# The second layer's experts in plain fp32 matmuls, with whole weight chunks in a ring of 17

## The diff under test

The experts' products are single fp32 matmuls on the weights as they come from memory. The rounded and rest buffers are gone, and so are the instructions of ScalarE, GpSimd and VectorE that filled them. A chunk comes in one transfer of 384 KB. The ring has 17 places: 11 in a buffer of its own, asked for at the end of the first stage's transfers, and 6 in `fbuf`, asked for as before. A place is free again once the second product of its chunk is done. The hidden values have 4 buffers in place of 3.

```diff
-NR, N13, N2, NM = 6, 4, 3, 3
+N_OWN, N_LATE, NM = 11, 6, 4
+NR = N_OWN + N_LATE
...
+        ring = sb("ring", [P, N_OWN, 768])
+        late = fbuf[:].rearrange("p a b -> p (a b)").rearrange("p (n b) -> p n b", b=768)
...
+                def load_chunk(c):
                     if c >= NR:
-                        sp.wait_ge(s["f_2l"], c - NR + 1)
-                    sp.dma_start(raw2[:, c % NR], experts[c, :, 512:768]).then_inc(f_w2[c % NR], 16)
+                        sp.wait_ge(s["f_y"], c - NR + 1)
+                    sp.dma_start(chunk(c), experts[c]).then_inc(f_in[c % NR], 16)
...
+                for c in range(N_OWN):
+                    load_chunk(c)
                 for h in range(2):
                     sp.wait_ge(*at(h, "e_y", NE + 1))
-                for c in range(CH + AHEAD + 1):
-                    if c < CH:
-                        load_first(c)
-                    if c > AHEAD:
-                        load_second(c - AHEAD - 1)
+                for c in range(N_OWN, CH):
+                    load_chunk(c)
...
-                        pe.wait_ge(s["f_13l"], k + 1)
+                        pe.wait_ge(f_in[k % NR], 16 * (k // NR + 1))
                         if k == 0:
-                            pe.wait_ge(s["q_xh"], KC)
-                            pe.wait_ge(s["q_xl"], KC)
+                            pe.wait_ge(s["q_ta"], 1)
+                            pe.wait_ge(s["q_tv"], 1)
...
-                                last = split(FH[k % 4][:, n * HALF:(n + 1) * HALF],
-                                             (w13h[:, k % N13, w_at], w13l[:, k % N13, w_at]),
-                                             (XTh[:, kc, :], XTl[:, kc, :]), kc == 0, kc == KC - 1)
+                                last = mm(FH[k % 4][:, n * HALF:(n + 1) * HALF], chunk(k)[:, w_at], XT[0][:, kc, :],
+                                          start=(kc == 0), stop=(kc == KC - 1))
...
-                        pe.wait_ge(s["f_hl"], c + 1)
-                        pe.wait_ge(s["f_2l"], c + 1)
+                        pe.wait_ge(s["f_m"], c + 1)
...
-                            last = split(FY[e % 2][:, t * D:(t + 1) * D], (hmh[:, c % NM, toks], hml[:, c % NM, toks]),
-                                         (w2h[:, c % N2], w2l[:, c % N2]), hb == 0 and t == 0, hb == HB1 - 1)
+                            last = mm(FY[e % 2][:, t * D:(t + 1) * D], hmF[:, c % NM, toks], chunk(c)[:, 512:768],
+                                      start=(hb == 0 and t == 0), stop=(hb == HB1 - 1), skip_group_check=True)
...
-                    if k >= 1:
-                        rest_of_hidden(k - 1)
                     own.wait()
                     if k >= NM:
-                        v.wait_ge(s["f_hh"], k - NM + 1)
-                        v.wait_ge(s["f_hl"], k - NM + 1)
+                        v.wait_ge(s["f_y"], k - NM + 1)
                     V.tensor_tensor(hmF[:, k % NM, :], h13[:, HALF:S], hsF[:, k % 2, :], ALU.mult).then_inc(s["f_m"], 1)
-                    if k >= 1:
-                        rest_of_second(k - 1)
```

More of the change, by code:

```diff
@@ L55 @@
 CH = HB1 * (NE + 1)
-NR, N13, N2, NM = 6, 4, 3, 3
+N_OWN, N_LATE, NM = 11, 6, 4
+NR = N_OWN + N_LATE
 GATES_AT = 6
-AHEAD, BEHIND = 3, 3
+BEHIND = 3
 W_COLS = {"a_qk": 1024, "a_v": 512,
@@ L138 @@
 q_tp q_ta q_tv q_lg q_ls q_a q_e q_cmb
-q_xh q_xl f_13h f_13l f_2h f_2l f_h f_s f_m f_hh f_hl f_y f_ev ln5_ag ln5_ep ln5_rs f_ln f_out""".split()
+f_h f_s f_m f_y f_ev ln5_ag ln5_ep ln5_rs f_ln f_out""".split()
 def decoder(nc, x, ctx_in, mask, weights, rows, cols, consts, b2rows, ones, f0, experts, out, v_scr, o_scr, p_scr, n_scr):
@@ L198, in decoder @@
         hsF = r_out[0][:, 0:2 * HALF].rearrange("p (n s) -> p n s", n=2)
-        hmF = r_out[0][:, 2 * HALF:5 * HALF].rearrange("p (n s) -> p n s", n=NM)
+        hmF = r_out[0][:, 2 * HALF:6 * HALF].rearrange("p (n s) -> p n s", n=NM)
         ctok = r_qpos[1][0:SK, 0:D]
@@ L234, in decoder, with chunk @@
             base[name] = 0
-        f_w13 = [ctx.enter_context(nc.semaphore(f"f_w13_{i}")) for i in range(NR)]
-        f_w2 = [ctx.enter_context(nc.semaphore(f"f_w2_{i}")) for i in range(NR)]
+        f_in = [ctx.enter_context(nc.semaphore(f"f_in{i}")) for i in range(NR)]
+        def chunk(c):
+            n = c % NR
+            return ring[:, n] if n < N_OWN else late[:, n - N_OWN]
         def at(h, name, n=1):
@@ L276, in _ @@
             def _(sp):
-                def load_first(c):
+                def load_chunk(c):
                     if c >= NR:
[L280 to L284, removed]
-                        sp.wait_ge(s["f_2l"], c - NR + 1)
-                    sp.dma_start(raw2[:, c % NR], experts[c, :, 512:768]).then_inc(f_w2[c % NR], 16)
+                        sp.wait_ge(s["f_y"], c - NR + 1)
+                    sp.dma_start(chunk(c), experts[c]).then_inc(f_in[c % NR], 16)
                 def load_weights(first, end, done):
@@ L731, in _ @@
                                 w_at = slice((2 * n + kc) * P, (2 * n + kc + 1) * P)
-                                last = split(FH[k % 4][:, n * HALF:(n + 1) * HALF],
-                                             (w13h[:, k % N13, w_at], w13l[:, k % N13, w_at]),
-                                             (XTh[:, kc, :], XTl[:, kc, :]), kc == 0, kc == KC - 1)
+                                last = mm(FH[k % 4][:, n * HALF:(n + 1) * HALF], chunk(k)[:, w_at], XT[0][:, kc, :],
+                                          start=(kc == 0), stop=(kc == KC - 1))
                         last.then_inc(s["f_h"], 1)
                     if k == 0:
-                        pe.wait_ge(s["q_ta"], 1)
-                        pe.wait_ge(s["q_tv"], 1)
                         for t in range(HN):
@@ L868, in _ @@
                       accum_out=rsum[0][:, j:j + 1]).then_inc(s["d_ex"], 1)
[L870 to L884, removed]
                 act.wait_ge(s["xt4_ps"], 1)
@@ L896, in _ @@
                 act.wait_ge(s["q_tp"], 1)
-                A(XTh[:, 0, :], bank[0][:, 0:HALF], ACT.Copy).then_inc(s["q_xh"], 1)
                 A(XT[0][:, 0, :], bank[0][:, 0:HALF], ACT.Copy).then_inc(s["q_ta"], 1)
[L899 to L904, removed]
-                    if k >= 1:
[L907 to L911, removed]
+                for k in range(CH):
+                    act.wait_ge(s["f_h"], k + 1)
+                    if k >= 2:
+                        act.wait_ge(s["f_m"], k - 1)
+                    A(hsF[:, k % 2, :], bank[2 + k % 4][:, 0:HALF], ACT.Tanh, scale=0.5).then_inc(s["f_s"], 1)
                     if k == GATES_AT:
@@ L914, in _ @@
                         A(ga[0][:, 1, :, 0:1], ga[0][:, 0, :, 0:1], ACT.Exp).then_inc(s["q_e"], 1)
-                    if k < CH - AHEAD:
-                        split_first(k + AHEAD)
-                    if k >= 1:
-                        split_second(k - 1)
             @block.gpsimd
@@ L972, in _ @@
                     .then_inc(s["x1_bias"], 1)
[L975 to L981, removed]
                 rsqrt(4)
-                for c in range(AHEAD, CH):
-                    rest_of_first(c)
                 rsqrt(5)
@@ L1384, in _ @@
                 v.wait_ge(s["q_tp"], 1)
[L1386 to L1391, removed]
                 V.tensor_copy(XT[0][:, 1, :], bank[1][:, 0:HALF]).then_inc(s["q_tv"], 1)
@@ L1433, in evacuate @@
                     last.then_inc(s["f_ev"], 1)
[L1435 to L1445, removed]
                 gate = gates()
@@ L1465, in _ @@
                         evacuate((k - BEHIND) // HB1 - 1)
-                rest_of_hidden(CH - 1)
-                rest_of_second(CH - 1)
                 evacuate(NE)
```

## The computation

```python
def _L1_ffn_ref(x, w_router, w1, w3, w2, sw1, sw3, sw2):   # x: 256 features, hidden 512, 8 experts, top 2
    probs = jax.nn.softmax(xf @ w_router, axis=-1)
    top_vals, top_idx = jax.lax.top_k(probs, TOP_K)
    gates = top_vals / jnp.sum(top_vals, axis=-1, keepdims=True)
    ...
    h1 = jnp.einsum('td,edh->eth', xf, w1)
    h3 = jnp.einsum('td,edh->eth', xf, w3)
    y = jnp.einsum('eth,ehd->etd', jax.nn.silu(h1) * h3, w2)
    out = jnp.einsum('etd,te->td', y, cw)
    out = out + jax.nn.silu(xf @ sw1) * (xf @ sw3) @ sw2
    return out.reshape(b, s, d)
```

## Baseline

| what | value |
|---|---|
| time, median of 3 runs | 383.84 us (382.93 to 384.64) |
| span of the profiled execution, slowest of 8 cores | 397.4 us |
| spans of the eight cores in it | 377.9 to 397.4 us |
| TensorE busy | 335.0 us, 84% of the span |
| VectorE busy | 225.8 us, 57% |
| ScalarE busy | 141.8 us, 36% |
| GpSimd busy | 72.2 us, 18% |
| granted TensorE clock, last ten of 40 slices, in tenths | 9 9 9 9 9 9 9 9 9 7 |
| granted TensorE clock of core 4 from 238 to 242 us | 1.00 |
| DMA, last ten slices, GB/s | 32 168 129 152 172 183 167 106 30 26 |
| expert weights, first part | 36 transfers of 256 KB, 3.0 us to landing |
| expert weights, second part | 36 transfers of 128 KB, 2.7 us to landing |

### Its profile

The page is one execution under the profiler, slowest core; times in us unless marked ns, Lnnn a source line. Parts: engine busy times, 40 slices in busy tenths (PEclk is TensorE's granted clock), DMA queues, the critical chain, the costliest instruction groups (busy, mean ns, idle before and its releaser), DMA issues.

```text
span 397.4 us, 6371 instructions; the slowest of 8 cores (377.9 to 397.4 us)
## 1 busy us (share of the span) xinstructions
PE 335.0 (84%) x1701; PEld 229.6 (58%) x1701; DVE 225.8 (57%) x544; ACT 141.8 (36%) x334; POOL 72.2 (18%) x69
## 2 busy tenths in 40 slices
PE   2991436999999995699899998898788988999991
PEld 1780213422323334377768876775437878999991
DVE  1172759820200034758467676344424989999994
ACT  1340000144445340133254622122003655666650
POOL 0100200000000000200322200001402535565520
PEclk9886566688888886778578889999969999999997
DMA  7769993625211412000000001500401545665300
GB/s 174 214 138 104 184 201 42 181 43 225 40 13 16 74 18 41 0 0 3 0 0 2 0 0 34 153 0 3 119 0 32 168 129 152 172 183 167 106 30 26
DMA packets 38602, 31.68 MB, mean 80 GB/s; under 512 B 15700, under 2 KB 32924, under 8 KB 38172
## 3 DMA queue, kind: packets, MB, share of 16 engines
q1 hardware_dynamic: 38568, 31.28, 34.4%
HBM read 27.81 MB, written 3.46 MB: 79 GB/s over the span
## 4 chain that ended last, share of the span: by engine, by line
PE 63%; DVE 12%; issue 9%; DMA 7%; SPq 4%; ACT 3%; DVEq 1%; POOL 1%; POOLq 0%; ACTq 0%
PE bank L502 12%; PE bank L385 9%; PE bank L594 4%; PE bank L716 4%; PE bank L486 4%; PE bank L718 3%; PE bank L717 3%; PE bank L390 3%; SPq L311 3%; DMA p_scr<-r_parts 3%; DMA r_k<-p_scr 2%; PE bank L468 2%; PE bank L554 2%; DMA W<-in_weights 2%; PE bank L650 2%
## 5 line engine op out<-in xcount | busy, mean ns | idle before, releaser
L796 ACT ACTIVATE r_parts<-bank 128x512 f32<-128x512 f32 (+3 forms) x64 | 26.7, 436 | 79.8 <-PE bank L489 79.4
L977 POOL TENSOR_TENSOR w13l<-fbuf,w13h 128x512 fp32r<-128x512 f32 x36 | 47.2, 1314 | 40.8 <-ACT w13h L874 39.4
L502 PE MATMUL bank<-r_parts,r_k 128*48 128x512 f32 (+3 forms) x128 | 53.0, 516 | 0.0
L716 PE MATMUL bank<-XTh,w13h 128*128 128x256 f32 x144 | 40.9, 284 | 1.8 <-DVE XTl L1390 1.8
L468 PE MATMUL bank<-r_q,r_qpos 96*128 96x128 bf16 (+3 forms) x64 | 22.3, 407 | 22.0 <-DVE r_q L1140 15.0
L717 PE MATMUL bank<-XTh,w13l 128*128 128x256 f32 x144 | 40.7, 283 | 0.0
L718 PE MATMUL bank<-XTl,w13h 128*128 128x256 f32 x144 | 40.7, 282 | 0.0
L1163 DVE RECIPROCAL r_k<-r_k 128x256 f32<-128x256 f32 x4 | 7.0, 1749 | 50.6 <-DMA r_k<-o_scr 50.6
L929 POOL TENSOR_SCALAR veps<-mv 128x2 f32<-128x2 f32 x6 | 1.4, 226 | 160.1 <-DVE mv L997 160.1
L1444 DVE TENSOR_TENSOR w2l<-fbuf,w2h 128x256 fp32r<-128x256 f32 x36 | 28.8, 799 | 1.0 <-ACT w2h L880 0.3
L716 PEld LDWEIGHTS bank<-XTh,w13h 128*128 128x128 f32 x144 | 27.6, 192 | 2.0 <-issue 2.0
(11 more groups left out here) (201 smaller groups left out, 685.5 us busy)
## 6 DMA issues: line engine op xcount, KB each, us to landing
fbuf<-in_experts SPq DMA_DIRECT2D x36, 256.0 KB, 3.0
fbuf<-in_experts SPq DMA_DIRECT2D x36, 128.0 KB, 2.7
fbuf<-in_f SPq DMA_DIRECT2D x1, 2304.0 KB
W<-in_weights SPq DMA_DIRECT2D x1, 1544.0 KB, 7.8
p_scr<-r_parts SPq DMA_DIRECT2D x6, 256.0 KB, 7.5
r_q<-p_scr SPq DMA_DIRECT2D x12, 128.0 KB, 6.3
r_k<-p_scr SPq DMA_DIRECT2D x12, 128.0 KB, 7.7
W<-in_weights SPq DMA_DIRECT2D x1, 1280.0 KB, 12.8
```

The source lines that it names most:

```text
L502: mm(m_[2 + head % 2][0:3 * DH, P * jj:S], vpos[h][:, n, :], pt[h][:, n % 4, 0:P * (NJ - jj)], start=(jj == 0), stop=(jj == NJ - 1), skip_ ...
L716: mm(dst, lh, rh, start=start, stop=False, skip_group_check=True)
L796: A(pt[h][:, m % 4, 0:n_q], m_[m % 2][:, 0:n_q], ACT.Exp).then_inc(g["a_ex"], 1)
L977: pool.tensor_tensor(w13l[:, c % N13], raw13[:, c % NR], w13h[:, c % N13].bitcast(F32), ALU.subtract)\
```

## A guess before measuring

It took the last stage as bound by TensorE issue with VectorE nearly as full; 88.9 - 52.5 + 1.2 = 37.6 us saved, so 383.8 becomes about 347 us, range 342 to 355.

## On the chip

Change in run time: +2.5%.

The kernel became slower. The first five executions after the change had a median of 394.22 us, against 383.84 us before: ratio 1.0247, 95% interval 1.0202 to 1.0291. The same kernel measured again on another chip, with the kernel before beside it, took 389.56 us against 383.85 us: ratio 1.0153, interval 1.0131 to 1.0176. It is slower in both; how much slower differs by some 4 us between the two, and in the two traces the stage takes up to 98.5 us in the first and up to 96.7 us in the second. The forecast was 347 us.

The account below looks back on a forecast made before the run.

Parts of the forecast that it names:

- The pace of fp32: Second layer's experts: 216 fp32 matmuls, 0.22 us apart as sixteen in 3.69 us were, cost TensorE 47.7 us.
- The way it could end on the other side: Fp32 matmuls with fresh weights paced by 0.43 us each: 216 take 93 us, kernel about 389 us; chance of slower 0.02.
- What bounded the stage before: Second layer's experts: 88.9 us bound by TensorE issue, 648 matmuls 0.12 us apart, with VectorE nearly as full.
- VectorE's share: Same stage: VectorE's remaining instructions, 0.25 us of waits per chunk and 3 us of gates make 49 us; stage taken as 52.5.
- The start of the stage: Before the first expert matmul: the copies and differences that split X go, saving about 1.2 us.
- The ring: Weight transfers in the stage: 19 chunks, 7.5 MB, need about 187 GB/s; at most a short wait late.
- The clock: TensorE's clock in the second layer's experts: taken as full, as in the stage before.

Follow-up runs that it names:

- the ring of six: Kernel after the change with six chunks in the first layer's expert buffer, nothing loaded early: first 383.7 to 427.0 us, again 387.13 us, ratio 1.0104.

## Looking back

### Why the prediction was wrong

The main cause of the outcome is the price of an fp32 matmul on TensorE. One 128x256 fp32 matmul costs 0.432 us, two records 0.216 us apart, and stands in place of three split matmuls of 0.12 us, 0.36 us together. In plain fp32 the stage of the second layer's experts took 94.0 us at full clock (with the ring of six), against 88.6 us before; with the changed kernel's expert products issued as three bf16 matmuls each it took 74.2 us, and as one bf16 matmul each 43.1 us. The kernel times went along: 389.6 to 394.2 us with fp32, 367.2 us with three bf16 matmuls per product, 337.7 us with one. The 5.4 us by which the stage grew at full clock stand beside 5.7 us for the whole kernel on the second chip. This price of an fp32 matmul agrees with the Trainium skill, "FP8 and Floating Point Precision", section "TensorE Precision Notes", which has true fp32 run as four passes through the array: here 0.432 us beside 0.11 us for one bf16 pass, a factor of 3.9.

Point by point:

- **The pace of fp32, the step that failed.** The prediction took sixteen fp32 records in 3.69 us, 0.22 us apart, for sixteen matmuls of the program and multiplied 0.22 us by the 216 matmuls counted in the code: 47.7 us. The pace per record was right (0.216 us), the unit was wrong: the sixteen records were eight matmuls of the program (q and k of the second layer's self-attention, two blocks each of two matmuls). The trace before could have told it. The first layer's experts issue 2 halves x 9 experts x 2 token tiles = 36 matmuls in one line, and the page before lists that line as x72:

```profile
L594 PE MATMUL bank<-fbuf,r_qpos 128*128 128x256 f32 x72 | 21.5, 430 | 1.6 <-DVE r_qpos L1282 1.4
```

  With 432 records in place of 216 the same sum gives 432 x 0.216 = 93 us of TensorE in the stage and a loss, not a gain.
- **The way it could end on the other side.** It was named with about the right time, 216 matmuls of 0.43 us and 389 us in all, but with another mechanism (weights that do not overlap), and it was dismissed with the same sixteen records, with a chance of 0.02 for a slower kernel. The overlap was in fact there; that a matmul is two records was not seen. Its 0.43 us was the printed duration of one record; that this is also twice 0.216 us is luck, as a record lasts 0.379 us in the changed stage at full clock.
- **What bounded the stage before.** The prediction put it down to TensorE's issue with VectorE nearly as full. By its own pace 648 x 0.12 = 78 us, so some 11 us of the 88.6 us were not TensorE's issue. With 648 TensorE records as before, but as bf16, without the splitting work and with the new ring, the stage took 74.2 us. So the relief was real: 14 us, of which up to 648 x 0.01 = 6.5 us may be bf16's closer pace (0.11 us against 0.12 us), so 8 to 14 us. That it came from the splitting work is argued: the trace before has TensorE waiting in the stage for VectorE's split results and not for a transfer. Plain fp32 took back 94.0 - 74.2 = 20 us at full clock, and some 3 us more at the lower one.
- **VectorE's share.** The prediction gave it 49 us, and 52.5 us to the stage. With one bf16 matmul per product the whole stage took 43.1 us on most cores, so the estimates for waits and gates were 6 us or more too high; that had no part in the miss. The prediction's sum, 383.8 - 37.6, gives 346.2 us, which it wrote as about 347.
- **The start of the stage.** The copies and differences of X were put at 1.2 us. TensorE's wait before its first expert matmul went from 1.8 us to 0.7 us, so about 1.1 us was saved: this term was right.
- **The ring.** That transfers would not hold the stage was right. The need was put at 187 GB/s where the trace had shown up to 183; the kernel with one bf16 matmul per product drew 271 GB/s without one wait of TensorE on a transfer, and the fp32 kernel drew at most 161 GB/s in a slice of its stage.
- **The clock.** It was taken as full. In the changed kernel it fell, to 0.81 at the lowest, for part of the stage, which cost 2.7 to 4.5 us beside 94 in its first trace. The kernel before fell as low, on cores 2 and 3, for most of its stage, and lost no more (91.3 us against 88.6), where VectorE was nearly full at either clock (9.85 us of 10). Its windows of core 2 (0.81) and core 5 (1.00):

```profile
330.00:340.00 10.00, 10.00 (x77) 10.00 (x77) 9.85 (x21) 6.48 (x17) 5.17 (x4) 0.81 0.61 169
...
330.00:340.00 10.00, 9.83 (x81) 9.56 (x81) 9.85 (x19) 6.26 (x17) 5.86 (x5) 1.00 0.60 165
```

  77 against 81 records in 10 us there; in the plain fp32 stage 39 against 48. The stage that only TensorE bounds paid for the whole fall (39/48 = 0.81).

### What to carry to other kernels

Count the records of a matmul in the trace against the matmuls that the code issues before a pace is multiplied: for fp32 there are two records of 0.216 us each per 128x256 matmul, and two of them are dearer than three split ones at 0.12 us. A change that relieves three engines and loads the fourth, when that one is nearly full itself, has to be summed on the fourth first. Where splitting is what fills VectorE, the thing worth trying is to keep the three passes and take the splitting work elsewhere: the run with three bf16 matmuls per product puts what that could bring at 8 to 14 us of this stage, an estimate, as no run kept the three split matmuls without the splitting work beside them.

### What the runs showed of the hardware

- The granted clock can fall to 0.81 in the middle of a dense stage and come back while TensorE stays full: on core 0 of the changed kernel it was 0.81 from 300 to 310 us and 1.00 from 320 us on, with TensorE busy all the time. The Trainium skill, "TensorE: Matmul & The Clock Gate", Part 1, names a limit that takes a whole die to 13/16 of the clock and holds it while the load lasts. The level agrees (13/16 is 0.8125). The holding does not, and in one trace of the same fp32 matmuls (with the ring of six), with all eight cores full, the clock was 1.00 through the stage. Nor was it the whole die in the kernel before: cores 2 and 3 stood at 0.81 for most of their stage, and cores 0 and 1 of the same die had 1.00 through theirs. The measurement decides.
- Weights load beside a running matmul at this size: the record of an fp32 matmul lasts 0.379 us and the next starts after 0.216 us, each with a weight load of 0.190 us.
- The transfers of 384 KB reached 271 GB/s on one core, at a DMA share of 0.97, in the kernel with one bf16 matmul per product, which runs on all eight cores.
